# Weights loaded as fp32 behind four x tiles, value banks copied by ScalarE, bursts of VectorE split over steps, mask rows in quarters

**Trace summary.** The page is one execution under the profiler, slowest core; times in us unless marked ns, Lnnn a source line. Parts: engine busy times, 40 slices in busy tenths (PEclk is TensorE's granted clock), DMA queues, the critical chain, the costliest instruction groups (busy, mean ns, idle before and its releaser), DMA issues.

```text
span 1701.2 us, 30864 instructions; the slowest of 8 cores (1680.2 to 1701.2 us)
## 1 busy us (share of the span) xinstructions
PE 1359.4 (80%) x9715; PEld 559.5 (33%) x9715; DVE 1015.0 (60%) x1965; ACT 1230.7 (72%) x1348; POOL 139.2 (8%) x162
## 2 busy tenths in 40 slices
PE   0787767965668778887578888899899999868997
PEld 0343322322224322342133333343334333323332
DVE  2677488636555467757586546654845576372345
ACT  2677676865657777888578967887778878789881
POOL 3111000030011100000000200001101010020000
PEclk9999998978888899999799999999999999989998
DMA  9433521253989422214222253235325340114566
GB/s 194 144 100 106 65 60 32 63 112 84 146 156 164 88 41 54 63 41 68 69 54 54 92 83 54 32 35 69 38 38 63 44 54 4 53 51 148 165 195 228
DMA packets 193546, 144.78 MB, mean 85 GB/s; under 512 B 139885, under 2 KB 165485, under 8 KB 191954
## 3 DMA queue, kind: packets, MB, share of 16 engines
q0 software_dynamic: 76640, 51.02, 20.7%
q1 hardware_dynamic: 101152, 82.72, 17.7%
q10 hardware_dynamic: 15600, 9.08, 2.0%
HBM read 136.76 MB, written 46.79 MB: 108 GB/s over the span
## 4 chain that ended last, share of the span: by engine, by line
PE 43%; DVE 23%; issue 12%; ACT 10%; DMA 8%; SPq 2%; ACTq 1%; another core or an unknown queue 1%; DVEq 1%
PE PS L776 8%; PE PA L798 7%; ACT pt L1535 7%; PE PB L798 7%; PE PG L675 3%; PE PG L469 3%; PE PG L660 3%; DMA a_scr<-bx 3%; PE PG L441 3%; DVE r_q L824 2%; PE PS L721 2%; PE PG L420 2%; DVE FA L1169 2%; SPq L1589 1%; DVE r_s L826 1%
## 5 line engine op out<-in xcount | busy, mean ns | idle before, releaser
L1535 ACT ACTIVATE pt<-PS 128x1024 bf16<-128x1024 f32 x1024 | 1019.0, 1025 | 297.6 <-PE PS L776 270.6
L798 PE MATMUL PA<-pt,vt 64*128 64x512 bf16 x2048 | 551.7, 391 | 61.8 <-DVE osb L875 57.8
L798 PE MATMUL PB<-pt,vt 64*128 64x512 bf16 x2048 | 552.3, 392 | 0.9 <-remote 0.7
L776 PE MATMUL PS<-qt,kt 64*128 64x512 bf16 x2048 | 413.9, 394 | 104.6 <-ACT pt L1535 97.6
L798 PEld LDWEIGHTS PA<-pt,vt 64*128 64x128 bf16 x2048 | 193.5, 97 | 161.5 <-issue 84.0
L776 PEld LDWEIGHTS PS<-qt,kt 64*128 64x128 bf16 x2048 | 110.6, 95 | 360.5 <-issue 303.3
L798 PEld LDWEIGHTS PB<-pt,vt 64*128 64x128 bf16 x2048 | 192.2, 97 | 90.2 <-issue 15.0
L824 DVE CAST r_q<-PG 128x512 bf16<-128x512 f32 x112 | 76.8, 686 | 95.2 <-PE PG L420 61.5
L420 PE MATMUL PG<-ckv,wk 128*128 128x512 bf16 x256 | 76.5, 401 | 12.9 <-DVE r_q L824 5.4
L441 PE MATMUL PG<-wv,ckv 128*128 128x128 bf16 x1024 | 75.9, 224 | 7.7 <-DVE vt L851 6.0
L699 PE MATMUL PS<-idbf,FA 128*128 128x128 bf16 x256 | 22.7, 241 | 73.0 <-ACT FA L1499 73.0
(11 more groups left out here) (242 smaller groups left out, 1634.3 us busy)
## 6 DMA issues: line engine op xcount, KB each, us to landing
FA<-x SPq DMA_DIRECT2D x32, 512.0 KB, 3.8
bx<-x SPq DMA_DIRECT2D x32, 256.0 KB
sg_scr<-osb SPq DMA_DIRECT2D x32, 256.0 KB, 2.4
a_scr<-bx SPq DMA_DIRECT2D x32, 256.0 KB, 2.9
mt_scr<-FA SPq DMA_DIRECT2D x32, 256.0 KB, 9.6
FA<-fw POOLq DMA_DIRECT2D x32, 256.0 KB, 4.7
FA<-fw POOLq DMA_DIRECT2D x8, 1024.0 KB, 8.4
FA<-sg_scr SPq DMA_DIRECT2D x16, 512.0 KB, 5.8
```

Source lines behind the costliest of these rows:

```text
L776: m = e.matmul(sb_[:, h * 512:(h + 1) * 512], kt[64 * h:64 * h + 64, p % 2, kc * 128:(kc + 1) * 128], qt[64 * h:64 * h + 64, p % 2, qb * 5 ...
L798: m = e.matmul(PB if h else PA, vt[r, p % 2, k, 64 * h:64 * h + 128], pt[r, k % RING, h * 512:(h + 1) * 512], start=(k + cross == 0), stop ...
L1535: e.activation(pt[:, i % RING, :], s_bank(i), AF.Exp, scale=0.125).then_inc(sem["a_ex"], 1)
```

**Old kernel.**

| what | us |
| --- | --- |
| time, median of three (1698.27 to 1717.16) | 1699.96 |
| the profiled execution's own time | 1702.83 |
| its span (slowest core; the others from 1680.2) | 1701.2 |
| first start of an attention exponential (L1535) | 202.3 |
| last start of one | 1664.7 |
| TensorE busy | 1359.4 (80%) |
| ScalarE busy | 1230.7 (72%) |
| VectorE busy | 1015.0 (60%) |
| ScalarE, one 128x512 PSUM bank to SBUF (L1514) | 0.679 |
| VectorE, one 128x512 PSUM bank to SBUF (L875) | 0.681 |
| VectorE, one transpose of 128x2048 mask elements (L1289) | 2.307, eight of them |

**Reference program.**

```python
def _layer(x, ...):                       # x: [4, 4096, 1024]
    xn = _layernorm(x)
    s = attn(xn)                          # first network
    g = _silu(second(xn))                 # second network
    return x + s * g

def attn(x):                              # H = 16 heads of 64
    h = layernorm(x) * ln_scale + ln_bias
    c_q, c_kv = h @ w_down_q.T, h @ w_down_kv.T          # 1024 -> 512
    q, k, v = c_q @ w_up_q.T, c_kv @ w_up_k.T, c_kv @ w_up_v.T
    q, k = rope(q), rope(k)
    return softmax(q k^T / 8) v @ w_out.T + x

def second(x):                            # one in eight tokens
    weights = x @ router_w + router_b
    idx = sort(top_k(weights, 512).indices[:511])
    x_sel, pos_sel, w_sel, m_sel = (rows of x, position_ids, weights, mask[idx][:, idx])
    hn = rmsnorm(x_sel, ln1)
    a = softmax(rope(hn @ wq) rope(hn @ wk)^T / 8 + m_sel)
    x1 = x_sel + (a @ (hn @ wv)) @ wo
    x2 = x1 + gelu(rmsnorm(x1, ln2) @ w1) @ w2
    return zeros_like(x).at[idx].set(x2 * w_sel) + x * (1 - (weights > thr))
```

**Change tried.**

- Start: the broadcast of the router's weights is issued first; only four constants come before the tiles, eight more at tile 12. The down weights are loaded as fp32 on the queue of the x tiles, wdkv after tile 3 and wdq after tile 5, into tiles that are idle then; VectorE makes the scaled bf16 weights and ScalarE an unscaled bf16 copy for the bias products, which move to steps 5 and 8. The up weights of the first pairs are loaded at tiles 6 and 16. Transposes, down products and their evictions are ordered anew, the first keys one tile later.
- Value banks: ScalarE copies PA and PB, after its exponential of step 3 of the next unit. The quotient, three pieces at steps 4, 5, 6 before, is six pieces at steps 5, 6, 8, 9, 11, 12. `bs` has its own buffer (it was `osb`); the pieces of `base` are two steps apart.
- Second network: its rope has tiles of its own, so it no longer waits for the other's; bursts of several operations are one a step; one round of the threshold search takes 8 steps (5 before), and other stages have more or fewer empty steps.
- Mask: 16 gathers of 1024 elements in place of 8 of 2048, into two buffers in turn; 32 transposes of 512 elements, at most one or two a step, into three buffers; positions travel with the table `statt` and are gathered with it.

```diff
-GATHER_STEPS = 12
-MASK_STEPS = 30
-FINAL_STEPS = 17
-BASE_AT = (12, 24)
+GATHER_STEPS = 16
+MASK_STEPS = 24
+POS_STEPS = 4
+FINAL_STEPS = 29
+BASE_AT = (15, 26)
+BASE_OUT = (22, 31)
+QUOT_AT = (5, 6, 8, 9, 11, 12)
+X1_STEPS = 14
+RMS_STEPS = 12
-ROUND_STEPS = 5
-NCONST = 11
+ROUND_STEPS = 8
+NCONST = 4
+NLATE = 8
...
     # tensor_av
             if kc == 0 and u > 0:
-                e.wait_ge(sem["v_fl"], u)
+                e.wait_ge(sem["a_fl"], u)
...
     # vector_prog
-        def copies(u):
-
-            e.wait_ge(sem["p_av"], QUADS * (u + 1))
-            if u >= 1:
-                e.wait_ge(sem["v_ot"], u)
-            if 2 * u < BASES:
-                e.wait_ge(sem["dBS"], 64 * (u + 1))
-            e.tensor_copy(osa, PA).then_inc(*c.up(sem["v_own"]))
-            e.tensor_copy(osb, PB).then_inc(sem["v_fl"], 1)
-
         def quotient(u, k):
             if k == 0:
-                e.wait_ge(sem["v_fl"], u + 1)
+                e.wait_ge(sem["a_fl"], u + 1)
+                e.wait_ge(sem["v_b"], min(BASES, 2 * u + 2))
...
             for k in range(4):
+                yield None
-            for _ in range(6):
-                yield None
+            for n in range(X1_STEPS):
+                kk = n - (X1_STEPS - 6)
+                if kk == 0:
+                    e.wait_ge(sem["dXB"], 16 * 4)
+                if 0 <= kk < 4:
+                    e.tensor_scalar(x1[:, kk, :], x1[:, kk, :], stc[:, kk, 1:2], stc[:, kk, 2:3], ALU.subtract, ALU.mult).then_inc(*c.up(sem["v_own"]))
+                yield None
...
-        def mask_rows(n):
-
-            e.wait_ge(sem["dM1"], 16 * (n + 1))
-            if n:
-                e.wait_ge(sem["dMT"], 16 * 4 * n)
-            e.transpose(m2, m1).then_inc(sem["v_mt"], 1)
-            AT[("mt", n)] = side.now
+        def mask_rows():
+
+            n = masks[0]
+            if n == 32:
+                return
+            n2, bh = divmod(n, 2)
+            h, k = divmod(n2, 4)
+            part = 2 * h + bh
+            if bh == 0:
+                e.wait_ge(sem[f"dMA{n2 % 2}"], 16 * (n2 // 2 + 1))
+            if k == 0 and part >= 3:
+                e.wait_ge(sem[f"dMT{part % 3}"], 64 * (part // 3))
+            e.transpose(m2[part % 3][:, :, k, :], m1[n2 % 2][:, 512 * bh:512 * bh + 512].rearrange("p (b i) -> p b i", b=16)).then_inc(sem["v_mt"], 1)
+            masks[0] += 1
+            if k == 3:
+                AT[("mt", part)] = side.now
...
-            if it == 4:
-                e.wait_ge(sem["p_vb"], 1)
-                e.wait_ge(sem["dWD"], 32)
-                e.tensor_copy(vb, cb[0][:, 0:2 * CC]).then_inc(*c.up(sem["v_own"]))
-                for w in (wdkv, wdq):
-                    for dc in range(DC):
-                        m = e.tensor_scalar(w[:, dc, :], w[:, dc, :], g2c[:, dc:dc + 1], None, ALU.mult)
-                        if w is wdq and dc == DC - 1:
-                            m.then_inc(sem["v_gw"], 1)
+            if it in (4, 7):
+                e.wait_ge(sem["dWD" if it == 4 else "dWQ"], 16)
+                st, w = ((skv, wdkv), (sq, wdq))[it // 5]
+                for dc in range(DC):
+                    m = e.tensor_scalar(w[:, dc, :], st[:, dc, :], g2c[:, dc:dc + 1], None, ALU.mult)
+                m.then_inc(sem["v_gw"], 1)
...
-            if u and kc == 3:
-                copies(u - 1)
-            if u and 4 <= kc < 7:
-                quotient(u - 1, kc - 4)
+            if u and kc in QUOT_AT:
+                quotient(u - 1, QUOT_AT.index(kc))
...
     # scalar_prog
+        def copies(u):
+
+            e.wait_ge(sem["p_av"], QUADS * (u + 1))
+            if u >= 1:
+                e.wait_ge(sem["v_ot"], u)
+            e.activation(osa, PA, AF.Copy).then_inc(*c.up(sem["a_own"]))
+            e.activation(osb, PB, AF.Copy).then_inc(sem["a_fl"], 1)
...
+        e.dma_start(out=rwb, in_=rw_in.partition_broadcast(128)).then_inc(sem["dRW"], 16)
+        for dst, src in ((small, cst["c_small"]), (idbf, cst["c_idbf"]), (g2c, g2_in), (b2c, b2_in)):
             e.dma_start(out=dst, in_=src).then_inc(sem["dC"], 16)
-        e.dma_start(out=rwb, in_=rw_in.partition_broadcast(128)).then_inc(sem["dRW"], 16)
...
+            if it in (4, 7):
+                e.wait_ge(sem["dWD" if it == 4 else "dWQ"], 16)
+                st, w = ((skv, ukv), (sq, uq))[it // 5]
+                e.activation(w, st, AF.Copy).then_inc(sem["a_un"], 1)
...
             e.activation(pt[:, i % RING, :], s_bank(i), AF.Exp, scale=0.125).then_inc(sem["a_ex"], 1)
+            if u and kc == 3:
+                copies(u - 1)
...
     # sync_prog
             e.dma_start(out=xb[it % 6], in_=x_in[it * 128:(it + 1) * 128, :]).then_inc(sem[f"dX{it % 6}"], 16)
+            if it in (3, 5):
+                st, w = ((skv, wdkv_t), (sq, wdq_t))[it // 4]
+                e.dma_start(out=st, in_=w.rearrange("(c p) o -> p c o", p=128)).then_inc(sem["dWQ" if it == 5 else "dWD"], 16)
...
     # gpsimd_prog
-        for dst, src in ((wdkv, wdkv_t), (wdq, wdq_t)):
-            e.dma_start(out=dst, in_=src.rearrange("(c p) o -> p c o", p=128)).then_inc(sem["dWD"], 16)
-        for p in range(2):
-            up = sem["dUA"] if p == 0 else sem["dUB"]
...
+            if it not in (6, 16):
+                continue
+            p, up = (0, sem["dUA"]) if it == 6 else (1, sem["dUB"])
```

More of the change, by code:

```diff
@@ L177, in step @@
         u, kc = divmod(i, NKC)
-        if kc == 12 and u > 0:
+        if kc == (20 if u == NU - NQB + 1 else 12) and u > 0:
             self.due.append(u - 1)
@@ L259, in build_program @@
     bx = sb("bx", [128, 512], F32)
-    bs = osb
+    bs = sb("bs", [128, 512], F32)
+    rln, r12, nmr, w_pm = (den[:, NT * k:NT * k + NT] for k in range(4))
+    bn = den[:, 128:152].rearrange("p (a c) -> p a c", a=2)
+    tok, pos = osb[:, 0:NT].bitcast(I32), osb[:, NT:2 * NT].bitcast(I32)
     bxo = bx.bitcast(BF16)[:, 0:512]
@@ L325, in build_program @@
     rwb = ff(52, D)
+    skv = pt.rearrange("p r q -> p (r q)").bitcast(F32).rearrange("p (c o) -> p c o", c=DC)
+    sq = kt.rearrange("p a t -> p (a t)").bitcast(F32).rearrange("p (c o) -> p c o", c=DC)
+    ukv, uq = (cq[:, 2 * k:2 * k + 2, :].rearrange("p a t -> p (a t)").rearrange("p (c o) -> p c o", c=DC) for k in range(2))
+    wjunk = osa.bitcast(BF16)
     pas32 = fb(16, NT * THR).rearrange("p (t c) -> p t c", t=THR)
@@ L332, in build_program @@
     diag = fb(21, 128)
+    mtmp, rank, tokf, ridx = (ff(22 + 0.125 * k, NT) for k in range(4))
+    mhi, mtie, msel = (fb(22.5 + 0.0625 * k, NT) for k in range(3))
+    crep = fb(23, 128)[0:32]
     oh = [fb(56 + k, KSEL) for k in range(4)]
     iota = ff(64, KSEL)
-    digits = fb(60, KSEL)
+    digits, digm = fb(60, KSEL), fb(61, KSEL)
     hnt = fb(0, DC * 512).rearrange("p (c t) -> p c t", c=DC)
@@ L340, in build_program @@
     fcos, fsin = ff(24, 512), ff(26, 512)
-    ln1b = ff(28, D)
+    ln1b = ff(24, D)
     mask = ff(28, 4 * 512).rearrange("p (k q) -> p k q", k=4)
-    m1, m2 = ff(36, 2048), ff(44, 2048)
-    xs = [ff(52 + 4 * j, D) for j in range(2)]
+    m1 = [ff(28 + 4 * k, 1024) for k in range(2)]
+    m2 = [ff(36 + 8 * j, 2048).rearrange("p (b k i) -> p b k i", b=16, k=4) for j in range(3)]
+    xs = [ff(8 + 4 * j, D) for j in range(2)]
     hn = fb(60, D)
-    th, tw, tz = ff(28, 512), ff(30, 512), fi(32, 512)
-    tzf = ff(32, 512)
+    th, tw, tz = ff(62, 512), ff(64, 512), fi(60, 512)
+    tzf = ff(60, 512)
     fq = [fb(36 + 2 * j, 512) for j in range(2)]
@@ L550, in ffn @@
                 yield True
-            for _ in range(10):
+            for _ in range(POS_STEPS + 6):
                 yield None
@@ L620, in ffn @@
                 yield True
-            for _ in range(6):
+            for _ in range(X1_STEPS):
                 yield None
@@ L636, in ffn @@
                     yield True
-            for _ in range(8):
+            for _ in range(RMS_STEPS):
                 yield None
@@ L686, in head, with transposes, bias_products @@
                 yield from v_turn(0, b2)
+        def transposes(it):
+            e.wait_ge(sem["a_h"], it + 1)
+            if it >= 2:
+                e.wait_ge(sem["a_ht"], it - 1)
+            if it == 0:
+                e.wait_ge(sem["dC"], 16 * NCONST)
+            for dc in range(DC):
+                m = e.transpose(tpb[it % 2][:, dc * 128:(dc + 1) * 128], hb_[it % 2][:, dc * 128:(dc + 1) * 128], idbf)
+            m.then_inc(sem["p_tp"], 1)
+        def bias_products(row):
+            e.wait_ge(sem["a_un"], row + 1)
+            e.wait_ge(sem["v_b2"], 1)
+            for cs in range(CC):
+                for dc in range(DC):
+                    m = e.matmul(gb[1][:, 4 * row + cs:4 * row + cs + 1], (ukv, uq)[row][:, dc, cs * 128:(cs + 1) * 128], b2bf[:, dc:dc + 1],
+                                 start=(dc == 0), stop=(dc == DC - 1))
+            m.then_inc(sem["p_vb"], 1)
         nc_ = 0
@@ L691, in tensor_prog @@
             tb, j = divmod(it, 4)
[L692 to L697, removed]
```

(81 more changed lines are left out.)

276 lines of the change are left out of this document (147 added, 129 removed).

**Forecast.** Before the first exponential the router's weights bound it, afterwards ScalarE and TensorE in turn, with stops from VectorE and transfers. Terms -12, -17, -20, -6 and -5 us sum to -60 us, so 1640 us; range 1590 to 1678 us.

**After the run.** The edit saved 4.2% of the run time.

The changed kernel takes 1636.69 us (median of four; 1629.1 to 1638.1), the one before 1698.27 to 1717.16. In some executions of any kernel the cores of one die run at a lower granted clock and the time is some per cent longer; ranges and ratios here leave these out. The ratio is 0.9584, with a 95% interval of 0.948 to 0.9688: some 4% faster. The profiled execution took 1635.28 us.

What follows compares the result with a forecast made beforehand.

Steps and rivals of the forecast that it cites:

- Start: Before the first exponential: the router's weights' broadcast, stood on for 21.07 us, issued first lands some 15 us earlier; -12 us.
- Value banks: Attention: TensorE's 57.8 us wait for VectorE's copy of PB shrinks with the copies on ScalarE, which has idle time; -17 us.
- Gathers and mask: Stretches from 400 to 550 us, 33 us short on ScalarE: more buffers and quarter-size pieces give back about two thirds; -20 us.
- The stretch from 800 us: Stretch from 800 us, where ScalarE is 12.5 us short: split bursts give back half; -6 us.
- Smaller bursts elsewhere: Rest of the kernel: smaller bursts of operations save time; -5 us.
- The way to the other side: Attention: copies delay each next exponential 1.4 us unabsorbed, 43 empty steps push the end; about 1735 us; slower: chance 0.06.

**Why the prediction was right, and which terms were not.**

The prediction was 1640 us; 1636.69 us was measured. The way forecast was right and the sum held, but three of its terms did not, and that they cancelled is luck: the start gave 32 us where 12 were forecast, the attention 30 where 48 were.

**The main cause of the gain.** Half of it is the start: the first attention exponential comes at 170.8 us in place of 202.9, while the whole time by the cores' medians falls from 1685.9 to 1626.1 us. Undone one by one, the old order of constants and broadcast costs 12.6 us, the old place of the first keys on VectorE 12.4 us, and the cast of the down weights on GpSimd's queue 3.4 us: 28.4 of the 32.1 us (one run each; the start scatters by under 1 us between kernels that share it). The other half is in the attention, 1446.9 to 1416.9 us; of it the copies on ScalarE carry 11 us by the trace (21 us by the ratios of the runs, whose intervals overlap).

**Start, forecast -12 us, measured -32 us.** The step that failed is the size. The prediction saw the chain standing 21.07 us on the broadcast, expected it some 15 us earlier, and was right that the order of issue is what counts: the first normalized tile came at 17.8 us in place of 33.8, and with eleven constants ahead of the broadcast again at 30. VectorE had stood 27.2 us for the last of those constants and only 1.7 us for the broadcast itself. What the prediction missed is the pace after that. It counted the later first keys as a small cost; they are the second large gain. VectorE, in order, had read TensorE's key product so soon that it stood for it, the next tile's statistics came late, and ScalarE and TensorE, which need them, stood in turn. In the changed kernel a tile takes 4.0 us in place of 5.0 from tile 12 on; with only the one tile of slack between the product and its reading undone it takes 4.6 us, VectorE's wait for the product from 80 to 165 us goes from 0.9 to 7.6 us, and ScalarE's for the statistics from 5.7 to 20.6 us. What carries the other 0.4 us a tile was not taken apart.

**Value banks, forecast -17 us, measured -11 to -21 us.** The term held. TensorE's wait for the copy of PB went from 57.8 to 5.9 us, and ScalarE took the 64 copies, of 0.60 us and not the 0.68 counted, into idle time: they start the next exponential 0.9 us later, and the two steps after make up for it. Two reservations: with the copies back on VectorE the wait was 27.2 us, not 58, so half of it had gone through other parts of the change; and the 11 to 21 us belong to the last 21 us of wait (27.2 to 5.9); what the first 31 us gave was not taken apart. The Trainium skill, VectorE: DVE Perf Modes, Specifications, has ScalarE placed closer to PSUM; the traces agree for the plain copy: 128x512 from a PSUM bank took 0.59 to 0.60 us on ScalarE, 0.68 us on VectorE. They do not for the copy with a bias to bf16, which took ScalarE 0.68 us as well.

**Gathers and mask, forecast -20 us, measured nothing in its own stretch.** The step that failed is the wait. The prediction had the stage stand on transposes that wait for transfers, and more buffers were to free them. VectorE's wait for the mask's writes in these four units stayed at 20.9 us, 20.8 before. Quarters do help: with the mask in halves again the four units take 237.5 us, against 221.1. But what they shorten is another wait. Writing runs of 128 elements in place of 32, SyncE takes 39.4 us to issue the 32 mask writes in place of 80.4, and behind them, on the same engine, stand the writes and loads of the base pieces; ScalarE's wait for those loads in these units is 26.6 us, 44.6 with halves and 17.9 in the kernel before. So other parts of the change had made the stage longer, 237.5 us against 218.2, mostly by stops in front of base pieces, and the quarters took most of that back. The link is read from SyncE's rows (eight mask writes for 11.4 us right ahead of the write-out that the stop of 16 us waits for); no run took the mask's writes off SyncE.

The whole run gains nothing from the quarters either: the shorter stage and its step numbers move all later work of the second network, and a cast of 2048 KB of output weights, 27.1 us long and with 80.9% of the DMA engines' time from 775 to 805 us, now begins four steps ahead of a base piece whose 256 KB load then takes 21.9 us. ScalarE and TensorE stand for 22.8 us in unit 12; with the mask in halves the cast falls ten steps later, and the stops beside it are 11 us in sum. Units 11 to 14 lose the 16.1 us that the stage had won.

**The stretch from 800 us, forecast -6 us from split bursts, measured nothing.** This reading was wrong. ScalarE was 12.5 us short there, and VectorE's copy waited 11.7 us in it for a write that shared the DMA engines with the same cast; split bursts do not reach that wait, and a like hole is at 750 us in the changed kernel. The row of VectorE's waits for that stretch would have told it. That the cast is what held the write is read from the traces of three kernels in which it falls on different steps; no run moved it alone. The Trainium skill, DMA: Bandwidth & Descriptors, Queues, rings and completion order, says that an engine takes turns between queues by whole packets; that the load was held long though in a queue of its own is what the trace shows, how many turns it needed is not.

**Smaller bursts elsewhere, forecast -5 us.** Units 7 to 10 gained 15.5 us and units 15 to 31 16.8 us, of which the ScalarE copies are 1.0 us and 6.8 us (the latter of units 16 to 31). The rest goes with the split quotient, base pieces and rounds and with the second network's own rope tiles, which were not undone one by one; that they carry it is argued, not shown.

**The way to the other side.** It was that ScalarE's copies delay every next exponential by 1.4 us with nothing to absorb it, and that 43 more empty steps push the end: about 1735 us. (Its terms do not give that number: +27 us for the copies alone is 1727, with 43 steps of 1.4 us 1787.) The delay came, 0.9 us a unit, and was absorbed; the end was not pushed, the time after the last exponential's start grew by 1.2 us. What the change did make worse is what the prediction did not name: four steps in place of eight between the write-out of `bx` and its next use. With the first base piece two steps and its write-out three steps earlier the attention took 14.7 us less in one trace (two runs, 1617.38 and 1630.44 us, against 1629.1 to 1638.1), though the stands in front of base pieces fell by 5 us only, from 79 to 74.

**What stays open.** How much of the start is the constants and how much the broadcast; what the base pieces would gain if the mask's writes and the cast stood elsewhere; where the 14.7 us of the moved base pieces come from; and how the gain of units 7 to 10 and 15 to 31 divides among the smaller bursts.

**What to carry to other kernels.**

Where several engines go through one fixed order, a product and its reader want a step of slack more than they want to be early: one tile of it was worth 12 us of a start that the chain put down to a broadcast. A background transfer of 2 MB went here with stops of 11 to 23 us in small transfers beside it, so find it in the profile first and place it where nothing waits for a load. A load can be late since the engine that issues it is still issuing something else: read that engine's own rows ahead of the load. And a gain inside one stage counts only after the alignment of what follows has been looked at: compare unit by unit, not only totals.

**Not expected of the hardware.**

A 256 KB load that took 2.8 us in the median took 21.9 us beside a 2048 KB cast from memory to memory issued by GpSimd, though the two were issued by different engines; the cast itself took 18.2 us in one kernel and 27.1 us in the other. Issuing 32 writes of 256 KB took SyncE 77.4 us in the kernel before and 39.4 us in the changed one, where they go out in runs of 128 elements in place of 32. The last of four small constants at the start needed 12.07 us to land, and with all eleven ahead, the largest of 256 KB, the last held its reader until 23.0 us.
